# Five 128-row products in place of six of 96 for 192-channel float32r projections

## The diff under test

The 192 channels are held as a chunk of 128 rows and a chunk of 64, whose 64 rows are stored twice, below each other, in the weights and in the transposed activations. In the second chunk the "low" activations hold the high part in the first 64 rows and the low part in the last 64, so one product of 128 rows gives high by high and high by low of these channels; a last product of 64 rows gives low by high. With the three products of the first chunk that makes five. The normalization writes the last 64 channels twice, in a second instruction per token tile; the low parts are made by two instructions in place of one. The weights and norm columns are loaded in three pieces each (33 DMAs), issued behind the second image's scatter; eight of the 19 earlier loads stay where they were. The first attention keeps its two chunks of 96.

```diff
-        late_shapes = {"fc1_0": (CH, 2, MLP), "fc1_1": (CH, 2, MLP),
-                       "wq1": (CH, 2, HEADS * D1), "wk1": (CH, 2, HEADS * D1), "wv1": (CH, 2, HEADS * D1)}
+        late_shapes = {"fc1_0": (P, 2, MLP), "fc1_1": (P, 2, MLP),
+                       "wq1": (P, 2, HEADS * D1), "wk1": (P, 2, HEADS * D1), "wv1": (P, 2, HEADS * D1)}
...
-        def three(a_parts, b_parts):
-
-            return (a_parts[1], b_parts[1]), (a_parts[1], b_parts[2]), (a_parts[2], b_parts[1])
+        def five(w, w_cols, x, x_cols):
+
+            _, wh, wl = w
+            _, xh, xl = x
+            half = slice(0, CB)
+            return ((wh[:, 0, w_cols], xh[:, 0, x_cols]), (wh[:, 0, w_cols], xl[:, 0, x_cols]),
+                    (wl[:, 0, w_cols], xh[:, 0, x_cols]), (wh[:, 1, w_cols], xl[:, 1, x_cols]),
+                    (wl[half, 1, w_cols], xl[half, 1, x_cols]))
+
+        def transpose_halves(t):
+
+            cols = slice(t * P, (t + 1) * P)
+            return (G_BANK[0][:, cols], xhat[:, t, 0:P]), (G_BANK[1][:, cols], xhat[:, t, P:2 * P])
+
+        def low_parts(done):
+
+            nc.vector.tensor_tensor(xnL[:, 0, :], xnT[:, 0, :], xnH[:, 0, :].bitcast(F32), ALU.subtract).then_inc(done, 1)
+            nc.vector.scalar_tensor_tensor(xnL[:, 1, :], xnH[:, 1, :].bitcast(F32), low_rows[:, 0:1], xnT[:, 1, :],
+                                           ALU.mult, ALU.add).then_inc(done, 1)
...
+        def chunks(dst, src):
+            return [(dst[:, 0], src[0:P]), (dst[0:CB, 1], src[P:C]), (dst[CB:P, 1], src[P:C])]
...
+        chunked = chunks(fc1w[0], a["L0_conv_fc1_w"]) + norm_chunks(1, "L0_conv_norm2_w", "L0_conv_norm2_b")
+        chunked += chunks(wq1, a["L1_conv_wq"]) + chunks(wk1, a["L1_conv_wk"]) + chunks(wv1, a["L1_conv_wv"])
+        chunked += chunks(fc1w[1], a["L1_conv_w1"])
+        chunked += norm_chunks(2, "L1_conv_ln1_scale", "L1_conv_ln1_offset")
+        chunked += norm_chunks(3, "L1_conv_ln2_scale", "L1_conv_ln2_offset")
...
-                    nc.vector.tensor_scalar(xhat[:, t, :], self.x(n, t), lnag[:, t, 0:1], lnrs[:, t:t + 1],
-                                            ALU.subtract, ALU.mult).then_inc(self.xhat, 1)
+                    if self.l == 0:
+                        parts = ((xhat[:, t, 0:C], self.x(n, t)),)
+                    else:
+                        parts = ((xhat[:, t, 0:P], self.x(n, t)[:, 0:P]),
+                                 (xhat[:, t, P:].rearrange("p (a c) -> p a c", a=2),
+                                  self.x(n, t)[:, P:].unsqueeze(1).broadcast_to([P, 2, CB])))
+                    for dst, src in parts:
+                        norm = nc.vector.tensor_scalar(dst, src, lnag[:, t, 0:1], lnrs[:, t:t + 1],
+                                                       ALU.subtract, ALU.mult)
+                    norm.then_inc(self.xhat, 1)
...
-                nc.vector.tensor_tensor(xns[2], xns[0], xns[1].bitcast(F32), ALU.subtract).then_inc(self.xl, 1)
+                low_parts(self.xl)
...
-                    for c in range(2):
-                        for i, (w, x) in enumerate(three(fc1s[self.l], xns)):
-                            mm = nc.tensor.matmul(self.hbank[(n.parity * NM + m) % 4][:, 0:T],
-                                                  w[:, c, m * P:(m + 1) * P], x[:, c, :],
-                                                  start=(c == 0 and i == 0), stop=(c == 1 and i == 2))
+                    for i, (w, x) in enumerate(five(fc1s[self.l], slice(m * P, (m + 1) * P), xns, slice(0, T))):
+                        mm = nc.tensor.matmul(self.hbank[(n.parity * NM + m) % 4][:, 0:T], w, x,
+                                              start=(i == 0), stop=(i == 4))
...
-                    for c in range(2):
-                        for i, (w, x) in enumerate(three(w_parts, xns)):
-                            mm = nc.tensor.matmul(G_BANK[b][0:CH, 0:T], w[:, c, g * CH:(g + 1) * CH], x[:, c, :],
-                                                  start=(c == 0 and i == 0), stop=(c == 1 and i == 2))
+                    for i, (w, x) in enumerate(five(w_parts, slice(g * CH, (g + 1) * CH), xns, slice(0, T))):
+                        mm = nc.tensor.matmul(G_BANK[b][0:CH, 0:T], w, x, start=(i == 0), stop=(i == 4))
...
-                    for c in range(2):
-                        for i, (x, w) in enumerate(three(xns, wv1s)):
-                            mm = nc.tensor.matmul(G_BANK[b][:, 0:half], x[:, c, t * P:(t + 1) * P],
-                                                  w[:, c, b * half:(b + 1) * half],
-                                                  start=(c == 0 and i == 0), stop=(c == 1 and i == 2))
+                    for i, (w, x) in enumerate(five(wv1s, slice(b * half, (b + 1) * half), xns, slice(t * P, (t + 1) * P))):
+                        mm = nc.tensor.matmul(G_BANK[b][:, 0:half], x, w, start=(i == 0), stop=(i == 4))
...
-            a0.sp(sp, load_later)
+            def load_chunked():
+                for dst, src in chunked:
+                    sp.dma_start(dst, src).then_inc(ld_chunked, 16)
+            a0.sp(sp, load_later, load_chunked)
```

More of the change, by code:

```diff
@@ L44 @@
 CH = C // 2
+CB = C - P
 MLP = 4 * C
@@ L173, in build @@
         wproj0 = sb("wproj0", [P, 3, C])
-        fc1w, fc1_low = zip(*(whole_and_low(f"fc1w{l}", [CH, 2, MLP]) for l in range(2)))
+        fc1w, fc1_low = zip(*(whole_and_low(f"fc1w{l}", [P, 2, MLP]) for l in range(2)))
         fc2w = [sb(f"fc2w{l}", [P, NM, C]) for l in range(2)]
-        wq1, wq1_low = whole_and_low("wq1", [CH, 2, HEADS * D1])
-        wk1, wk1_low = whole_and_low("wk1", [CH, 2, HEADS * D1])
-        wv1, wv1_low = whole_and_low("wv1", [CH, 2, HEADS * D1])
+        wq1, wq1_low = whole_and_low("wq1", [P, 2, HEADS * D1])
+        wk1, wk1_low = whole_and_low("wk1", [P, 2, HEADS * D1])
+        wv1, wv1_low = whole_and_low("wv1", [P, 2, HEADS * D1])
         wo1 = sb("wo1", [P, NPAIR, C])
-        lnw = [sb(f"lnw{i}", [CH, 2]) for i in range(4)]
-        lnb = [sb(f"lnb{i}", [CH, 2]) for i in range(4)]
+        lnw = [sb(f"lnw{i}", [P if i else CH, 2]) for i in range(4)]
+        lnb = [sb(f"lnb{i}", [P if i else CH, 2]) for i in range(4)]
         qb0 = sb("qb0", [CH, 2])
@@ L216, in build @@
         mhalf = sb("mhalf", [P, NT])
-        xhat = sb("xhat", [P, NT, C])
-        xnT, xnL = whole_and_low("xnT", [CH, 2, T])
-        xnH = sb("xnH", [CH, 2, T], F32R)
+        xhat = sb("xhat", [P, NT, 2 * P])
+        xnT, xnL = whole_and_low("xnT", [P, 2, T])
+        xnH = sb("xnH", [P, 2, T], F32R)
+        low_rows = sb("low_rows", [P, 1])
         xns = (xnT[:], xnH[:], xnL[:])
@@ L265, in build @@
         ld_later = sem("ld_later")
+        ld_chunked = sem("ld_chunked")
         ld_zeroed = sem("ld_zeroed")
@@ L269, in build @@
         zeroed = sem("zeroed")
+        low_rows_set = sem("low_rows_set")
         zeroed_pad = sem("zeroed_pad")
@@ L296, in norm_loads, with norm_chunks @@
             return [(lnw[i][:], col(a[w_], 2)), (lnb[i][:], col(a[b_], 2))]
+        def chunks(dst, src):
+            return [(dst[:, 0], src[0:P]), (dst[0:CB, 1], src[P:C]), (dst[CB:P, 1], src[P:C])]
+        def norm_chunks(i, w_, b_):
+            return chunks(lnw[i], a[w_]) + chunks(lnb[i], a[b_])
         def table_loads(i, name):
@@ L312, in build @@
         rest += [(obias[0][:], bcast(a["L0_conv_proj_b"])), (obias[1][:], bcast(a["L1_conv_bo"]))]
[L313 to L318, removed]
+        later = [(fc2w[0][:], a["L0_conv_fc2_w"].rearrange("(m p) n -> p m n", p=P)),
                  (fc2w[1][:], a["L1_conv_w2"].rearrange("(m p) n -> p m n", p=P)),
@@ L322, in build @@
                  (fc2b[0][:], bcast(a["L0_conv_fc2_b"])), (fc2b[1][:], bcast(a["L1_conv_b2"]))]
-        later += norm_loads(1, "L0_conv_norm2_w", "L0_conv_norm2_b")
-        later += norm_loads(2, "L1_conv_ln1_scale", "L1_conv_ln1_offset")
-        later += norm_loads(3, "L1_conv_ln2_scale", "L1_conv_ln2_offset")
+        chunked = chunks(fc1w[0], a["L0_conv_fc1_w"]) + norm_chunks(1, "L0_conv_norm2_w", "L0_conv_norm2_b")
[3 more added lines that the diff above has]
+        chunked += norm_chunks(3, "L1_conv_ln2_scale", "L1_conv_ln2_offset")
         late = []
@@ L430, in pe_norm @@
                         eng.wait_ge(self.norm.xhat, n.at(NT, t + 1))
-                        mm = nc.tensor.transpose(G_BANK[c][0:CH, t * P:(t + 1) * P],
-                                                 xhat[:, t, c * CH:(c + 1) * CH], ident[:])
+                        mm = nc.tensor.transpose(*transpose_halves(t)[c], ident[:])
                     mm.then_inc(self.xt[c], 1)
@@ L439, in act_norm @@
                 for dst in (xnT, xnH):
-                    nc.scalar.activation(dst[:, 0, :], G_BANK[0][0:CH, 0:T], ACT.Identity,
+                    nc.scalar.activation(dst[:, 0, :], G_BANK[0][:, 0:T], ACT.Identity,
                                          scale=lnw[2 * self.l + 1][:, 0:1], bias=lnb[2 * self.l + 1][:, 0:1])\
@@ L448, in dve_norm @@
```

(43 more changed lines are left out.)

## The program it belongs to

```python
# block 0: attention in 14 x 14 windows, 12 heads of 16
x  = x + attention0(layer_norm(x))
x  = x + gelu(layer_norm(x) @ fc1_w + fc1_b) @ fc2_w + fc2_b      # 192 -> 768 -> 192
# block 1: attention over all 256 tokens, 12 heads of 48
xn = layer_norm(x)
q, k, v = xn @ wq + bq, xn @ wk + bk, xn @ wv + bv                # 192 -> 576 each
logits = q @ k.T / sqrt(48) + bias_h(q) + bias_w(q)
x  = x + softmax(logits) @ v @ wo + bo
x  = x + gelu(layer_norm(x) @ w1 + b1) @ w2 + b2                  # 192 -> 768 -> 192
```

## Baseline

| | |
|---|---|
| median time | 911.63 us (two runs: 906.89 and 916.36) |
| profiled execution | 907.42 us, span 905.3 us |
| TensorE matmuls (PE) busy | 825.7 us, 91% of the span, 6794 of them |
| VectorE (DVE) busy | 512.5 us, 57% |
| ScalarE (ACT) busy | 434.7 us, 48% |
| chain that ended last | PE 74%, SPq 13%, DVE 4%, issue 3%, POOL 3% |
| lines of that chain | L1274 8%, L465 7%, L1103 6% (sync queue), L1122 3% (sync queue), L1550 3% (sync queue) |

### One profiled run, no edit

The page is one execution under the profiler, slowest core; times in us unless marked ns, Lnnn a source line. Parts: engine busy times, 40 slices in busy tenths (PEclk is TensorE's granted clock), DMA queues, the critical chain, the costliest instruction groups (busy, mean ns, idle before and its releaser), DMA issues.

```text
span 905.3 us, 18869 instructions
## 1 busy us (share of the span) xinstructions
PE 825.7 (91%) x6794; PEld 693.4 (77%) x6794; DVE 512.5 (57%) x1514; ACT 434.7 (48%) x1419; POOL 136.6 (15%) x243
## 2 busy tenths in 40 slices
PE   3588898999989898978997999999999999997998
PEld 2567676776868676678996878888878888875998
DVE  3066467675566866545533565757575757564452
ACT  1045355555454654453433564646555555554442
POOL 9110101101010101013222010101011010100211
PEclk9589699998899998589997899999999999999999
DMA  9482010100001010010004030321304040400001
GB/s 134 63 183 39 6 31 4 34 15 20 16 20 25 11 34 1 1 36 1 1 1 71 5 67 21 52 42 30 54 19 68 5 71 2 71 1 1 18 18 35
DMA packets 39918, 30.11 MB, mean 33 GB/s; under 512 B 13337, under 2 KB 37993, under 8 KB 39827
## 3 DMA queue, kind: packets, MB, share of 16 engines
q1 hardware_dynamic: 36488, 26.16, 15.9%
q0 software_dynamic: 2528, 2.35, 1.8%
q10 hardware_dynamic: 810, 0.40, 0.2%
HBM read 8.79 MB, written 1.57 MB: 11 GB/s over the span
## 4 chain that ended last, share of the span: by engine, by line
PE 74%; SPq 13%; DVE 4%; issue 3%; POOL 3%; DMA 2%; ACT 1%; DVEq 0%; POOLq 0%; ACTq 0%
PE bank L1195 10%; PE bank L1274 8%; PE bank L465 7%; PE bank L486 7%; PE bank L895 6%; SPq L1103 6%; PE bank L1222 5%; PE bank L1202 4%; PE bank L912 4%; PE bank L1241 3%; PE bank L1079 3%; SPq L1122 3%; SPq L1550 3%; PE bank L1334 3%; PE bank L1013 2%
## 5 line engine op out<-in xcount | busy, mean ns | idle before, releaser
L655 ACT ACTIVATE Pb<-bank,nmax 128x256 f32<-128x256 f32 (+1 forms) x432 | 192.2, 453 | 102.5 <-DVE nmax L645 101.0
L645 DVE TENSOR_REDUCE nmax<-bank 128x2 f32<-128x392 f32 (+2 forms) x240 | 138.9, 579 | 32.5 <-PE bank L1195 30.7
L666 DVE TENSOR_SCALAR Pb<-Pb,rsum 128x196 f32<-128x196 f32 (+2 forms) x432 | 135.9, 352 | 8.6
L685 ACT COPY area<-bank 98x392 f32<-98x392 f32 (+1 forms) x144 | 77.1, 536 | 105.0 <-PE bank L1202 72.7
L1195 PE MATMUL bank<-K,Q 80*128 80x256 f32 x384 | 107.6, 406 | 6.9 <-DMA Q<-rel_dense 6.2
L895 PE MATMUL bank<-K,Q 80*128 80x196 f32 x384 | 96.2, 379 | 17.7 <-DMA Q<-dense_k 15.6
L1195 PEld LDWEIGHTS bank<-K,Q 80*128 80x128 f32 x384 | 69.3, 198 | 27.1 <-issue 14.4
L895 PEld LDWEIGHTS bank<-K,Q 80*128 80x128 f32 x384 | 72.2, 218 | 22.1 <-issue 10.2
L655 ACT ACTIVATION_READ_ACCUMULATOR Pb<-bank,nmax 128x1 f32 x432 | 87.4, 202 | 0.0
L475 ACT ACTIVATE area<-bank,fc1b 128x256 f32<-128x256 f32 x96 | 45.2, 475 | 66.9 <-PE bank L465 66.9
L685 DVE COPY area<-bank 60x128 f32<-60x128 f32 (+2 forms) x96 | 43.5, 453 | 59.5 <-PE bank L915 25.5
(11 more groups left out here) (141 smaller groups left out, 1514.0 us busy)
## 6 DMA issues: line engine op xcount, KB each, us to landing
Q<-dense_q SPq DMA_DIRECT2D x16, 288.0 KB, 4.9
K<-dense_k SPq DMA_DIRECT2D x16, 288.0 KB, 7.0
Q<-dense_q SPq DMA_DIRECT2D x48, 32.0 KB, 2.0
K<-dense_k SPq DMA_DIRECT2D x48, 32.0 KB, 2.0
Q<-rel_dense SPq DMA_DIRECT2D x32, 48.0 KB, 3.3
Q<-rel_dense POOLq DMA_DIRECT2D x32, 48.0 KB, 3.0
out<-x_all SPq DMA_DIRECT2D x8, 192.0 KB, 2.0
x_all<-in_x SPq DMA_DIRECT2D x1, 1344.0 KB, 7.5
```

The source lines that it names most:

```text
L645: nc.vector.tensor_reduce(nmax[0:sc.shape[0], u % 3, 0:sc.shape[1]], sc, AX.X, ALU.max, negate=True).then_inc(self.m_rdy, 1)
L655: nc.scalar.activation(Pb[u % 3][0:rows, t, 0:cols], sc[:, t, :], ACT.Exp, bias=nmax[0:rows, u % 3, t:t + 1], accum_out=esum[0:rows, u % 3 ...
L666: nc.vector.tensor_scalar(Pb[u % 3][0:rows, t, 0:keep], Pb[u % 3][0:rows, t, 0:keep], rsum[0:rows, u % 3, t:t + 1], None, ALU.mult).then_i ...
L685: copy(*self.pt_views(u)).then_inc(self.pt[self.pt_engine(u)], 1)
```

## A guess before measuring

The prediction took TensorE to set the pace where the change acts. From 911.6 us it subtracted 27 us of products and 5 us of loads, giving about 878 us, with a range of 864 to 893.

## On the chip

Slower: a run takes 6.1% more time than it did.

The changed kernel took 965.57 us (median of 11 runs, 958.29 to 970.35) against 909.15 us before (10 runs, 902.8 to 916.36): a ratio of 1.0609 with a 95% interval of 1.0555 to 1.0662. It is slower by about 56 us. The profiled execution took 968.58 us. Medians here are over all runs of a kernel; ratios compare only the runs within about 1.5% of a kernel's fastest one, so a ratio and a quotient of two medians can differ by a per cent.

What follows compares the result with a forecast made beforehand.

Steps and rivals of the forecast that it cites:

- 27 us of products saved: TensorE, MLPs and second attention: 22.6 us from MLP, query and key products plus 4.2 us from values, nearly all on the path.
- 5 us of earlier loads: Sync queue ahead of the second image's scatter: eleven issues leave, freeing at least 5 us; 5 us counted as gain.
- The step that failed: MLPs, queries and keys: each product costs its step, 4.24 us over 36, 0.118 us; one of six is dropped.
- That 128 rows cost no more than 96: TensorE products: filling 128 rows in place of 96 should not lengthen the step, since the columns stay 256.
- The second failed step: TensorE sets the pace where the change acts, so nearly all of the 27 us saved lies on the path.
- the wait for the two banks: Second attention: shorter query and key products merely wait for ScalarE and VectorE to empty their two banks.
- a way to no gain: Strongest case against: late chunk loads together with waits for the two banks; then about 900 us. Within 2%: chance 0.10.
- late loads: Sync queue: the chunk loads overrun the idle gap and hold up the third image's scatter by 15 us.
- the normalization's extra instructions: VectorE: one more per token tile, with the low parts' some tenths of a microsecond per image, covered by 3.90 us or slack.
- the chunk loads: Sync queue behind the second image's scatter: 33 issues take some 17 us and fit the idle 93.05 to 117.92 us.

## Afterwards

### Why the prediction was wrong

The prediction was 878 us, from 27 us of products saved and 5 us of earlier loads; measured were 965.57 us, against 909.15 us before.

- **The step that failed: each of the five products was priced at the same 0.118 us,** the step between the products of the kernel before. That holds for four. The fifth works on 64 rows, and it was never asked what the change of the row count does. It costs twice, going in and coming out: a group of five took 0.97 us in the MLPs, where five such steps are 0.59, and 0.93 us for queries and keys; six steps of before are 0.71 us. A saving of 0.12 us a group became a loss. Over 96 + 96 + 32 groups the entries and exits come to 96 x 0.385 + 96 x 0.34 + 32 x 0.385 = 82 us of TensorE's time, against 27 us saved. Measured over the whole timelines, from each product's start to the next matmul's, the groups took 228.3 us instead of 175.4, 53 us more.
- **This is the main cause, shown from both sides.** With the fifth product on 128 rows, all else as changed, the kernel took 908.19 us, 57 us less. With nothing of the change but the last of the six products cut to 64 rows, the kernel before went from 911.13 to 992.26 us. With half of the entries and exits (two 64-row products next to each other) the changed kernel took 925.97 us. Two neighbouring 64-row products took only 0.11 us more than one, so it is the change that costs, not the product; and 96 rows instead of 64 gave 907.26 us, so it is not any change of the row count.
- **That 82 less 27 comes so near to the 56 us measured is partly luck.** By stages of the profiled executions the two MLPs together grew by 36.1 us, where these prices give 26, and the second attention by 20.9 us, where they give 29. There TensorE had been idle for 6.4 of 310 us, which the longer groups filled, and the groups of before had already taken 0.775 us on average for queries and keys, not 0.71.
- The Trainium skill, "TensorEngine Tiling (Array Packing)", section Key Properties, says that changing the tiling mode drains TensorE. The Trainium skill, "TensorEngine Tiling (Array Packing)", section Available Configurations, lists 64 x 128 as a mode of its own. What was measured fits these two: the array loses 0.385 us at one 64-row product among 128-row ones, and nothing at one of 96 rows. That a product of 64 rows runs in that mode, no run here shows.
- **What exactly the time is stays open.** In the changed kernel the weight load of a product starts 0.11 us ahead of it, behind an earlier product, but at both changes it starts with its own product. The loss is 0.385 us where a load of 128 columns lists 187 ns, and 0.34 us where one of 96 columns lists 161 ns; two loads laid bare would explain nearly all of both. Waiting for the array to empty was not separated from that.
- **That 128 rows cost no more than 96 was right**: 0.117 against 0.118 us a step.
- **The second failed step: what is saved on TensorE was counted as saved at the end.** With the fifth product on 128 rows the kernel took 0.9952 of the time before, with an interval from 0.9844 to 1.0059: of the 27 us little or nothing was left. Three things took it.
  - The groups for queries and keys came in pairs every 1.45 us, where their ten products need 1.18, so that 7.0 us were saved there and not 11.3: the wait for the two banks, which the prediction had named as a way to no gain together with late loads, came true, and the late loads did not.
  - In the second attention matmuls had filled 98% of the time. With shorter products TensorE waited 13.6 us for the scatter of the position terms instead of 6.2, an image still took 42.75 us against 43.0, and the stage was 2.8 us shorter.
  - In the MLPs the loop of second layer, residual, statistics, normalization and transposes was as long as TensorE's own 8.60 us, and the normalization's extra instructions, which the prediction held covered by the second layer, made it 9.05 us. With one instruction per tile again it was 8.61 us. The loop stood in the chain of waits of the kernel before already, between the first two residuals of MLP 0:

```profile
408.37 0.56 DVE x_all L503
408.93 1.81 DVE relw_h L1467 x16
...
418.75 0.56 DVE x_all L503
```

  From residual to residual these are 10.38 us, of which 1.81 us are other work of VectorE (a table of position terms); without it 8.57 us are left.
- **The loads were right in kind and small**: the second image's scatter started 3.7 us earlier (5 us were forecast), and the chunk loads held up nothing. Whether these 3.7 us reached the end cannot be told: the first attention as a whole took 393.0 us against 388.5 before, within the range in which it varied (end of this document).
- **A smaller part of the loss lies in the clock at the start of each MLP.** The granted clock by stretch, in the changed kernel and, below, in the kernel before, at the first images of MLP 1 (the third number from the right):

```profile
880.00:885.00 5.00, 2.99 (x16) 2.13 (x15) 2.59 (x8) 1.98 (x5) 0.69 (x2) 0.89 0.00 0
885.00:890.00 5.00, 5.00 (x17) 3.65 (x17) 1.78 (x4) 1.42 (x3) 1.19 (x2) 0.50 0.00 0
890.00:895.00 5.00, 5.00 (x18) 4.10 (x18) 1.11 (x3) 1.97 (x4) 0.00 (x0) 0.50 0.01 3
895.00:900.00 5.00, 5.00 (x26) 4.87 (x24) 1.10 (x3) 0.00 (x0) 0.00 (x0) 0.75 0.00 0
```

```profile
836.00:841.00 5.00, 4.13 (x26) 4.13 (x27) 2.83 (x8) 1.51 (x4) 1.89 (x3) 0.77 0.00 0
841.00:846.00 5.00, 5.00 (x34) 5.00 (x34) 1.68 (x3) 2.24 (x5) 0.00 (x0) 0.89 0.00 0
```

In both kernels TensorE had waited some 2 us for the first normalized images, and the clock fell to the lower level (1.2 GHz). Worked out from such rows, it stayed there for 13.6 us in the changed kernel, whose products come in broken groups, and for 3.4 us in the kernel before; in MLP 0 it was about 27 against 4 us. The other kernels follow the number of entries and exits: with the kernel before and its last product cut to 64 rows 13.6 us in MLP 1 and 27 in MLP 0, with half of the steps 6.9 and 20, with the fifth product on 128 rows 3.4 and 10. The two MLP stages lost 36 us together, of which the steady images explain 16 x 1.5 = 24; the other 12 us lie in these starts. So the steps also kept the clock low for longer, in one profiled execution of each kernel; why they do so is not shown.

### What to carry to other kernels

Count matmuls by the rows they use as well as by number: one product of 64 rows among products of 96 or 128 cost more than the product that it was meant to save. Filling it up to 96 or 128 rows with terms that do no harm took the cost away, and placing two small products next to each other took away half of it. And before counting a saving on a busy engine, look for the next loop: here, at 98% busy, waits of nearly the same length stood behind it, and of the 27 us little or nothing was left until the normalization was shortened too (893.28 us, 0.982 of the time before, with the second copy left out).

### What the hardware showed beside

- A product of 64 rows costs 0.11 us like any other behind another one of 64 rows; going in and out costs 0.385 us with 128 columns of weights and 0.34 us with 96. Changing between 96 and 128 rows is free (steps of 0.12 us).
- The first attention, the same work in all of these kernels, took from 377.8 to 398.1 us in the profiled executions. From 95 us to its end the mean granted clock was 0.90 in the shortest and 0.83 in the longest. Differences of 10 us between a few runs of these kernels mean little without the stages.
